# Queries of layers 1 and 3 by token halves, with two maximum products behind each half

**Profiler page.** How to read it: one execution, slowest core, us unless ns; L and a number is a source line. 1 busy time by engine, 2 the same in 40 slices (tenths; PEclk the granted TensorE clock), 3 DMA queues, 4 the chain that set the end, 5 groups by cost and what they waited for, 6 DMA issues and landing times. The chain is left out here.

```text
span 2490.8 us, 41786 instructions
## 1 busy us (share of the span) xinstructions
PE 2321.6 (93%) x14312; PEld 1607.8 (65%) x14312; DVE 1768.3 (71%) x2886; ACT 974.3 (39%) x1340; POOL 1453.4 (58%) x830
## 2 busy tenths in 40 slices
PE   6989999999899998899999999997878699999995
PEld 5645555556799986555555578996567455555563
DVE  6976777772599997577777536984888567777726
ACT  3214444442433332344444423332421244444425
POOL 3547988885155553488888903551200089898850
PEclk9989999999799998999999989998789899999997
DMA  7563344442645234244435154432010433544300
GB/s 259 201 195 83 93 114 102 101 102 72 184 112 136 91 110 105 65 100 105 111 93 119 35 178 108 117 104 53 35 62 1 99 85 90 122 94 108 96 26 15
DMA packets 113736, 254.14 MB, mean 102 GB/s; under 512 B 45398, under 2 KB 68806, under 8 KB 112288
## 3 DMA queue, kind: packets, MB, share of 16 engines
q1 hardware_dynamic: 113632, 252.76, 38.5%
HBM read 227.59 MB, written 24.35 MB: 101 GB/s over the span
## 5 line engine op out<-in xcount | busy, mean ns | idle before, releaser
L1183 DVE TENSOR_REDUCE at_mx<-at_pm 112x1 f32<-112x500 f32 x1128 | 707.2, 668 | 288.9 <-PE at_pm L983 287.7
L1159 ACT ACTIVATE at_p<-at_sc 125x896 f32<-125x896 f32 x576 | 497.7, 915 | 582.8 <-PE at_sc L1017 582.5
L958 POOL TENSOR_TENSOR at_pp<-at_p 125x896 f32<-125x896 f32 x288 | 632.3, 2196 | 156.6 <-ACT at_p L1159 156.6
L1028 PE MATMUL at_cx<-at_p,keys_v 125*64 125x448 f32 x2304 | 495.7, 551 | 0.0
L965 POOL TENSOR_TENSOR at_pp<-at_pp 125x896 f32<-125x896 f32 x192 | 405.6, 2112 | 11.5
L983 PE MATMUL at_pm<-keys_kr,at_qr 64*112 64x500 f32 x1128 | 275.9, 447 | 17.3 <-DVE at_mx L1183 15.9
L1028 PEld LDWEIGHTS at_cx<-at_p,keys_v 125*64 125x64 f32 x2304 | 140.2, 136 | 208.6 <-issue 168.9
L983 PEld LDWEIGHTS at_pm<-keys_kr,at_qr 64*112 64x112 f32 x1128 | 135.5, 172 | 205.1 <-DVE at_mx L1183 152.8
L2037 POOL TENSOR_TENSOR ex_al<-ex_a,ex_ah 128x896 fp32r<-128x896 f32 x64 | 137.6, 2151 | 221.5 <-ACT ex_ah L2010 221.5
L1008 PE MATMUL at_sc<-at_qh,keys_kh 64*125 64x448 f32 x1152 | 220.2, 370 | 2.8 <-POOL at_ql L943 2.8
L1017 PE MATMUL at_sc<-at_shift,at_pick 64*125 64x448 f32 x1152 | 217.6, 366 | 0.0
(11 more groups left out here) (331 smaller groups left out, 3769.4 us busy)
## 6 DMA issues: line engine op xcount, KB each, us to landing
keys_kh<-keys_turned_high SPq DMA_DIRECT2D x96, 375.0 KB, 5.2
keys_kl<-keys_turned_low SPq DMA_DIRECT2D x96, 375.0 KB, 7.3
keys_kr<-keys_turned_high SPq DMA_DIRECT2D x94, 375.0 KB, 8.6
keys_v<-keys_roped SPq DMA_DIRECT2D x48, 375.0 KB
ex_cx<-choice SPq DMA_DIRECT2D x32, 336.0 KB, 4.9
ex_cx<-choice SPq DMA_DIRECT2D x32, 224.0 KB, 4.4
ex_cx<-choice SPq DMA_DIRECT2D x16, 448.0 KB, 4.5
w_f<-in_Wg SPq DMA_DIRECT2D x32, 192.0 KB, 2.9
```

What stands on the lines that cost most here:

```text
L958: nc.gpsimd.tensor_tensor(pp[:, slot, :, :], p[:, 2 * i % SLOTS, :, :], p[:, (2 * i + 1) % SLOTS, :, :], ALU.add).then_inc(paired.sem, 1)
L1028: last = nc.tensor.matmul(cx[64 * z:64 * z + 64, 0, 0:W], v[:, u, c, :], p[:, c % SLOTS, z, :], start=c == 0, stop=c == KC - 1)
L1159: nc.scalar.activation(p[:, c % SLOTS, :, :], sc[0:KP, c % 2, :, 0:W], ACT.Exp).then_inc(exped.sem, 1)
L1183: nc.vector.tensor_reduce(mx3[:, u, at:at + 1], pm[0:PW, m % 2, 0:MW], AX.X, ALU.max).then_inc(maxread.sem, 1)
```

**Timings so far.**

- time, median of 3: 2495.01 us (2491.07 to 2504.73)
- profiled execution's own time: 2492.66 us
- its span: 2490.8 us
- mean granted TensorE clock: 0.953
- PE busy: 2321.6 us (93%)
- DVE busy: 1768.3 us (71%)
- ACT busy: 974.3 us (39%)
- POOL busy: 1453.4 us (58%)
- pieces (L983), PE: 1128 of 447 ns mean
- their maxima (L1183), DVE: 1128 of 668 ns mean
- query products (L1049), PE: first at 985.0 us, last at 1981.2 us

**Task.**

```python
# x: (16, 56, 256), context kv_c: (16, 1500, 64), H = 16 heads, K = 128, D_C = 64
q_hk = (hidden_q @ Wq.T).reshape(b, s, H, K)          # hidden_q = layernorm(x)
q_big = jnp.einsum('bshk,hkq->bshq', q_hk, w_kc_q)
kv_rope = kv_c * cos[None] + _rotate_half(kv_c) * sin[None]
q_r = jnp.einsum('bshq,hqr->bhsr', q_big, W_qr)
k_r = jnp.einsum('bld,hdr->bhlr', kv_rope, W_kr)
scores = jnp.einsum('bhsr,bhlr->bhsl', q_r, k_r)
attn = jax.nn.softmax(scores, axis=-1)
ctx_c = jnp.einsum('bhsl,bld->bhsd', attn, kv_rope)
ctx_lat = jnp.einsum('bhsd,hkd->bshk', ctx_c, w_kc_kv)
out = ctx_lat.reshape(b, s, H * K) @ Wo.T
```

**Patch.** The queries are made in 16 steps instead of eight, six matmuls each: all pairs for the first token half, then all pairs for the second. Each step has a bank of its own out of four. The first two steps wait for the first two of four blocks of `xl`, the third for all of them and for the cleared row. Two pieces of the first entry stand behind each step from the fourth to the fifteenth, where three stood behind each pair from the third on and six after the last. ScalarE copies each half by itself; it rounds the second entry's queries after step 11 and makes the first entry's high part after step 13, both of which came after all pairs. (Left out here: one blank line.)

```diff
@@ -1040,14 +1041,19 @@
                     for y in range(2):
                         value(b, u, j, 2 * i + y)
 
-                def query(a):
-
-                    if a >= 2:
-                        pe.wait_ge(qkept.sem, qkept.at(a - 1))
-                    for n in range(2):
-                        for k, (c, w, x) in enumerate((c, w, x) for c in range(2) for w, x in ((K.Ah, K.xh), (K.Ah, K.xl), (K.Al, K.xh))):
-                            last = nc.tensor.matmul(sc[:, a % 2, n, 0:HN], w[:, a, c, :, :].rearrange("p z d -> p (z d)"),
-                                                    x[:, c, n * HN:(n + 1) * HN], start=k == 0, stop=k == 5)
+                def query(k):
+
+                    n, a = divmod(k, NA)
+                    if k < 2:
+                        pe.wait_ge(xlow.sem, xlow.at(2))
+                    elif k == 2:
+                        pe.wait_ge(xlow.sem, xlow.at(XB))
+                        pe.wait_ge(cleared.sem, cleared.at(1))
+                    elif k >= 4:
+                        pe.wait_ge(qkept.sem, qkept.at(k - 3))
+                    for i, (c, w, x) in enumerate((c, w, x) for c in range(2) for w, x in ((K.Ah, K.xh), (K.Ah, K.xl), (K.Al, K.xh))):
+                        last = nc.tensor.matmul(turned[:, k % 4, 0:HN], w[:, a, c, :, :].rearrange("p z d -> p (z d)"),
+                                                x[:, c, n * HN:(n + 1) * HN], start=i == 0, stop=i == 5)
                     last.then_inc(qmade.sem, 1)
 
                 if make_queries:
@@ -1058,17 +1064,13 @@
                             last = nc.tensor.transpose(to[:, c, n % 2 * 128:(n % 2 + 1) * 128], K.xn[:, n, c::2], K.ident[:, :])
                         if n % 2 or n == NT - 1:
                             last.then_inc(xturned.sem, 1)
-                    pe.wait_ge(xlow.sem, xlow.at(XB))
-                    pe.wait_ge(cleared.sem, cleared.at(1))
-
-                    for a in range(NA):
-                        query(a)
-                        if a >= 2:
-                            for m in range(NM * (a - 2), NM * (a - 1)):
+
+                    for k in range(2 * NA):
+                        query(k)
+                        if 3 <= k < 3 + MP // 2:
+                            for m in range(2 * (k - 3), 2 * (k - 3) + 2):
                                 piece(0, 0, 0, m)
-                    for m in range(NM * (NA - 2), MP):
-                        piece(0, 0, 0, m)
-                    pe.wait_ge(qkept.sem, qkept.at(NA))
+                    pe.wait_ge(qkept.sem, qkept.at(2 * NA))
                 else:
                     pe.wait_ge(cleared.sem, cleared.at(1))
                 rows(0, 0)
@@ -1141,13 +1143,20 @@
                         act.wait_ge(xturned.sem, xturned.at(n + 1))
                         have, to = turned_x(n)
                         nc.scalar.copy(K.xh[:, :, to], have).then_inc(xhigh.sem, 1)
-                    for a in range(NA):
-                        act.wait_ge(qmade.sem, qmade.at(a + 1))
-                        nc.scalar.copy(qr[:, 0, a * S:(a + 1) * S], sc[:, a % 2, 0, 0:S])
-                        nc.scalar.copy(qT[:, a, :].rearrange("p (n s) -> p n s", n=2), sc[:, a % 2, :, 0:HN]).then_inc(qkept.sem, 1)
-                    act.wait_ge(qkept.sem, qkept.at(NA))
-                rounded(1, 1)
-                high(0, 0)
+                    for k in range(2 * NA):
+                        n, a = divmod(k, NA)
+                        act.wait_ge(qmade.sem, qmade.at(k + 1))
+                        if n == 0:
+                            nc.scalar.copy(qr[:, 0, a * S:(a + 1) * S], turned[:, k % 4, 0:S])
+                        nc.scalar.copy(qT[:, a, n * HN:(n + 1) * HN], turned[:, k % 4, 0:HN]).then_inc(qkept.sem, 1)
+                        if k == NA + 2:
+                            act.wait_ge(qkept.sem, qkept.at(NA))
+                            rounded(1, 1)
+                        if k == NA + 4:
+                            high(0, 0)
+                else:
+                    rounded(1, 1)
+                    high(0, 0)
 
                 def step(b, u, j):
                     for c in range(KC):
@@ -1243,7 +1252,7 @@
                     nc.vector.tensor_tensor(K.x[:, t, :], K.x[:, t, :], pm[:, t, 0:D], ALU.add).then_inc(added.sem, 1)
     if make_queries:
         norm.end()
-        for c, n in ((xturned, XB), (xhigh, XB), (xlow, XB), (qmade, NA), (qkept, NA), (qround, -1)):
+        for c, n in ((xturned, XB), (xhigh, XB), (xlow, XB), (qmade, 2 * NA), (qkept, 2 * NA), (qround, -1)):
             c.base += n
     for c, n in ((made, ENDING), (added, ENDING), (const, 8), (cleared, 1), (qround, B), (qhigh, B), (qlow, B), (scored, B * KC), (exped, B * KC), (valued, B * KC), (paired, B * PAIRS),
                  (summed, B * (PAIRS - SUMS)), (dened, B * SUMS), (kept, B), (freed, B), (maxed, B * MP), (maxread, B * MP), (maxcomb, B), (rowed, B),
```

**Effect.** Run time went down by 0.86%.

| | before | after |
|---|---|---|
| time, median | 2498.91 us (5 runs, 2491.07 to 2504.73) | 2477.28 us (5 runs, 2468.70 to 2481.37) |
| ratio | | 0.9914, 95% interval 0.9894 to 0.9934 |
| span of the profiled execution | 2490.8 us | 2466.7 us |
| mean granted TensorE clock | 0.953 | 0.956 |
| PE busy | 2321.6 us | 2311.0 us |

What follows compares the result with a forecast made beforehand. The heads of layers 1 and 3 overlap with nothing, and scores wait for `rows`, so savings there count whole: twice 7.7 us is 15.4, 2495.0 - 15.4 = 2479.6, said as 2479 us, range 2472 to 2488.

Steps and rivals of the forecast that it cites:

- The first query product starts 1.35 us earlier a layer: Stage start: step 1 waits only for the second block of `xl`, so PE begins at about 983.7 us, 1.35 us earlier.
- A step with two pieces takes 2.0 us: Stage body: six matmuls take 1.8 us, the second piece 0.2, with no wait for the maximum; twelve steps are 24.0 us.
- The first 18 query products take about 5.3 us: Steps 1 to 3: ten query matmuls take 3.83 us at the lower clock, then start 0.20 us apart; about 5.3 us together.
- Layer 3 gains as much as layer 1: Heads of layers 1 and 3: the 7.7 us saved up to `rows` was counted twice, 15.4 us.
- The turning comes 2.1 us behind the last pieces' start: Stage end, before `rows`: the last step adds 1.2 us, the last copy and the combining about 0.7 us.
- The paced tail is gone: Stage end: no pieces left at the maximum's pace before `rows`, which starts at 1014.9 instead of 1022.60 us, 7.7 us earlier.
- Behind the turning nothing is gained and the lower clock comes again: Behind `rows`: six pieces still go at the maximum's pace, the lower clock is expected there again, and no gain is counted.

**Why the prediction was right, and where it was off.**

The forecast was 2479 us, 15.4 us faster; measured were 2477.3 us and 21.6 us faster than before. The place of the gain and its main part were right, its size was too small by over a quarter. That the time itself came out within 2 us of the forecast is in part luck: the kernel before was taken as 2495.0 us from three executions and is 2498.9 us by five, and those 3.9 us made up for most of the 6.2 us by which the gain was too small.

The main cause of the measured outcome is that PE no longer waits for maxima between and behind the query products, and most of that comes from the groups of two. The maxima are those that VectorE takes of the "pieces", the 24 products of the first entry that stand between the query products; the pieces have two PSUM banks in turn. A group of three with 12 query products came every 4.28 us, 1.85 us above its products; a group of two with six comes every 1.83 us, 0.61 us above them. The third piece cost 1.24 us: 0.77 us of waiting for its bank, then 0.47 us alone. The second runs beside the first and costs next to nothing. With nothing changed but groups of three instead of two, 15.3 us of the 21.7 us came back in the two stages, and the kernel took 2491.2 us, ratio 0.9969 to the kernel before. Below, "turning" is the set of small products that transpose the maxima once all pieces are done; the scores begin behind it. What single experiments give back overlaps, so those amounts don't add up to 21.7.

- *The first query product starts 1.35 us earlier a layer.* Right: 1.52 us. With the old wait put back alone exactly that was lost at this place; the two stages together lost 5.4 us, since more of the first query products also went at the lower clock.
- *A step with two pieces takes 2.0 us.* Right in kind (no wait for a maximum), off in size: 1.83 us. The second piece was counted with 0.2 us, while the trace has both pieces within 0.49 us. Over 11 distances this is 1.9 us a layer, 3.7 in all. That two maxima fit into a step is true by a narrow margin: they ended 0.05 us before the next group. The Trainium skill (TensorE: Matmul & The Clock Gate, section Why this matters for your kernels) says that matmuls over fewer than 128 rows run concurrently when they lie in distinct row groups. By that rule the second piece, which uses the other 64 rows, was to be counted as free, and the trace agrees (two in 0.49 us, one alone 0.47).
- *The first 18 query products take about 5.3 us, since ten go at the lower clock as in layer 1 before.* This step missed: up to the first piece, 24 products took 5.10 and 5.54 us, where the forecast had 7.1 for them and two switches. The granted clock was at its higher level, 2.4 GHz, from the second product on in layer 1 and from the fourth in layer 3. Against the sum of the forecast that is 3.6 us in all, 2.0 and 1.6. By the forecast's own rates the 18 products are 5.45 us (3.83 and eight times 0.20), not 5.3, a slip of 0.15 us a layer.
- *Layer 3 gains as much as layer 1.* Missed: up to the turning of the maxima layer 1 gained 11.3 us and layer 3 9.3. In layer 3 before no query product went at the lower clock, so its stage was shorter already (40.9 us from first transpose to turning against 42.4).
- *The turning comes 2.1 us behind the last pieces' start.* It was 2.52 us, 0.8 us more in all, with the last copy of queries ending last. This is the way back from pieces to query products, some 0.4 us, which the forecast had counted with the first products: so of the 3.6 us above only 2.8 are those products' own.
- *The paced tail is gone.* Right: with both token halves of a pair made one after the other, and therefore four of the pieces behind the last step, 6.1 us in the two stages came back.
- *Behind the turning nothing is gained and the lower clock comes again.* The scores did start at it, eight pairs in 2.99 us against 3.05. But the turning itself and the first pieces of the second entry ran still at the higher clock (eight small products in 0.37 us against 0.55), and the way to the first score fell from 4.22 to 3.70 us, 1.0 us in all. With the paced tail back the eight small products took 0.55 us again and the way 4.22 us; with groups of three and no tail they stayed at 0.37 and 3.70.

To the turning this adds up: 15.4 forecast, plus 3.7 for the steps and 3.6 for the first products, plus 0.3 for the start, less 0.8 for the end and 1.6 for layer 3's shorter stage before, is 20.6, and 11.3 + 9.3 is 20.6. With the 1.0 behind it, 21.7.

What stays open: whether the earlier start itself brings the clock back earlier. With the old wait put back alone ten and eight products were slow and the first 24 took 6.67 and 6.40 us; in the four kernels that start early they took 5.10 to 5.86 us. But layer 3 of the kernel before also starts late and had none slow. The part that hangs on it is some 1 us a layer. Open too is what the finer steps and the four banks give by themselves: no run keeps steps of 12 products and puts groups of two behind them.

**What to carry to other kernels.**

Where products are put between others to hide them and a slower engine empties their banks, the group must not be larger than the number of banks: here the third piece of a group cost 1.24 us of PE and the second 0.02. Finer steps of the work around them give more places for such groups, and an order that completes first what the hidden work needs (here one token half of all pairs) lets it end before the stage does. The trace shows the waits as idle time ahead of the hidden product's line, but the distance from group to group, less that of the work between, shows the whole cost: 1.85 us, of which 0.77 was idle time. Before a saving read in one place is taken twice, look at the second place: its clock can differ.

**What the runs showed of the hardware.**

Two products of 64 rows each (L984, 64x112 weights, 500 columns) in the two halves of the array's rows took 0.48 to 0.50 us together at the higher clock, one alone 0.47.

The clock's rise at the start of a stage was scattered. From the first transpose at the lower clock (0.50 granted), the query products reached 0.20 us apart 3.7 to 5.3 us later in the eight stages that start early (two layers of four kernels). In those that start late, with PE idle for 1.64 us between transposes and products, it was 8.7 us in layer 1 before, 8.7 and 8.0 us with the old wait put back alone, but within 5.2 us in layer 3 before.
